# One transfer and a row-wise copy for the weights of each expert in a mixture-of-experts kernel

## Chip, cores and metric

The kernel runs on one core of one Trainium2 chip. The metric is the device time of one execution in microseconds (us); lower is better.

## What is computed

The reference takes 64 images (3 x 96 x 96) and 64 texts of 128 tokens. It cuts each image into 36 patches, embeds and normalises them, joins them with the text (164 tokens of 128 channels an image), and runs two blocks with residuals: attention with rotary positions, then a second block of attention and a mixture of experts. The experts are where the change lies. Cut to that:

```python
probs = softmax(x2 @ wr)                       # 64 experts, 10496 tokens
gate_v, gate_i = top_k(probs, 2)
buf[e, slot] = x2 of the tokens that chose e   # capacity 656 an expert
h = gelu(einsum('ech,ehf->ecf', buf, w1) + b1) # 128 -> 512
y = einsum('ecf,efh->ech', h, w2) + b2         # 512 -> 128
out = x + sum over both choices of gate * y
```

All arithmetic is in float32. Each expert has w1 of 128 x 512 and w2 of 512 x 128, 256 KB each, and b2 of 128 values.

## The kernel before

Everything is written out by hand for five engines with semaphores. Three stages follow each other: patches and embedding, the two attention layers with the routing (tokens are scattered by GpSimd into `slots_x` in device memory, sorted by expert), and the experts; a short last stage gathers, weights and adds the results. The experts' stage goes over blocks of 128 slots. There are 228 blocks (`BLOCKS_MAX`), four to an iteration of the loop (`RING`), 57 iterations; tables made on the chip (`block_tables`) say which expert and which rows a block has, and blocks past the last real one do the same work on empty rows.

For each block `block_order` (L380) sets the same order on all engines:

- ScalarE's queue loads the block's 128 rows of 516 B from `slots_x` into one of four buffers `ex` (`load_rows`, L926, issued by `following_rows`, L944). ScalarE first waits there for `number_used`, that is until GpSimd has read the row numbers out of the buffer that is to be filled again.
- TensorE turns the rows (L780), VectorE copies the turned rows out of PSUM (L1479).
- VectorE copies the expert's w1 out of the ring `wring` into one of two tiles `w1c`, in four runs of columns (`copy_slots`, L1472 to L1479).
- TensorE makes the first product in four parts (L787), ScalarE applies bias and GELU to each part (`hidden`, L936, L941).
- TensorE makes the second product, with w2 read straight from the ring (L794). VectorE adds b2 (`results_before`, L1485).
- GpSimd takes the row numbers (`row_numbers`, L1092) and writes the result rows with an indirect DMA (`write_rows`, L1098).

The weights have a ring of eight experts, `wring`, with w1 in columns 0 to 511 and w2 in columns 512 to 1023 of each slot. The queue of SyncE fills it: `load_weights` (L457) issues three transfers an expert: w1 (L460), w2 (L461) and b2 broadcast to 128 partitions (L463). `landed` (L465) waits for them and counts up `weights_ready`, for which VectorE waits ahead of its copy. The first eight experts are loaded while the routing ends; each later one is issued when the expert that held its slot is done (`ey_ready` against the table `end_u`), and `landed` follows three experts behind. In w1 as the host passes it, column 4q + f belongs to position q of part f, since the host's b1 and w2 put four neighbouring hidden units on one partition. So the copy reads every fourth column:

```python
dve.tensor_copy(w1c[p % 2].rearrange("p (f q) -> p f q", f=FC),
                wring[:, bass.ds(look[0], 1), 0:F].rearrange("p o (q f) -> p (o f) q", f=FC))
```

Of the kernel before, what the change touches and what calls it, by code (L numbers as in the profile page):

```python
# [29 lines left out]
H = 128  # L30
# [3 lines left out]
E = 64  # L34
F = 512
FC = F // 128
# [19 lines left out]


def program(nc, x, txt, w_tok, b_tok, ln_g, ln_b, moves, ident_d, tri, rope, w_qk0, b_qk0, w_v0, b_v0,
            w_o0, w_qk1, one_row, w_v1, w_o1, g1, be1, g2, be2, w_r, w1, b1, w2, b2, out):
    with ExitStack() as ctx:  # L60
        def sb(name, shape, dt=F32):
            return ctx.enter_context(nc.sbuf_tensor(name, shape, dt))
# [1 line left out]
        def sem(name):  # L64
            return ctx.enter_context(nc.semaphore(name))
# [71 lines left out]
        wring = wide[:, 0:2 * WRING * F].rearrange("p (b w) -> p b w", b=WRING)  # L137
        w1c = [wide[:, (2 * WRING + i) * F:(2 * WRING + i + 1) * F] for i in range(2)]
# [149 lines left out]
        weights_in = [sem(f"weights_in{p}") for p in range(4)]  # L288
# [36 lines left out]
        def c2(n, a):  # L325
            return n * 2 + (a + 1)
# [8 lines left out]
        def n2(it, p):  # L335
            return it * 2 + (p + 1)

        def settled(eng):

            eng.sem_inc(waits_passed, 1)  # L340
# [68 lines left out]
        def first(n):  # L409
            return isinstance(n, int) and n == 0  # L410
# [3 lines left out]
        @block.sync  # L414
        def _(sp):
            for s in fin_out:
                sp.sem_inc(s, 32)
            for dst, src in patch_consts:
                sp.dma_start(dst, src).then_inc(patch_consts_in, 16)


            def load_patches(m, i):
                for b in range(GRP):
                    sp.dma_start(xs[i][b * NP:(b + 1) * NP, :, :, :],
                                 x[bass.ds((m * 2 + i) * GRP + b, 1)].rearrange("b c (i y) w -> (b i) c y w", y=16)
                                 ).then_inc(xs_in[i], 16)

            for i in range(2):
                load_patches(0, i)
            for dst, src in consts:  # L430
                sp.dma_start(dst, src).then_inc(consts_in, 16)
            with sp.Fori(0, B // GRP // 2 - 1) as m:
                for i in range(2):
                    sp.wait_ge(patch_rows, n2(m, i) + 1)
                    load_patches(m + 1, i)

            def load_image(p, image):
                sp.dma_start(hin[p][0:IMG, 0, :], tokens[image, :, :].rearrange("o n c -> (o n) c")).then_inc(hin_in[p], 16)
                sp.dma_start(hin[p][IMG:HALF, 0, :], txt[image, 0:HALF - IMG, :].rearrange("o n c -> (o n) c")
                             ).then_inc(hin_in[p], 16)  # L440
                sp.dma_start(hin[p][:, 1, :], txt[image, HALF - IMG:TXT, :].rearrange("o n c -> (o n) c")
                             ).then_inc(hin_in[p], 16)

            sp.wait_ge(tok_out, 16 + 16)
            for p in range(2):
                load_image(p, bass.ds(p, 1))
            sp.wait_ge(tok_out, 16 * 4 + 16)
            with sp.Fori(0, B // 2 - 1) as n:
                for p in range(2):
                    sp.wait_ge(h_ready[p], c2(n, 0))  # L450
                    load_image(p, bass.ds(n * 2 + (2 + p), 1))


            for p in range(2):
                sp.wait_ge(h_ready[p], c2(B // 2 - 1, 1))

            def load_weights(m, b):  # L457
                e = bass.ds(m * WRING + b, 1)
                done = weights_in[b % 4]
                sp.dma_start(wring[:, b, 0:F], w1[e, :, :].rearrange("o h f -> (o h) f")).then_inc(done, 16)  # L460
                sp.dma_start(wring[:, b, F:2 * F].rearrange("p (f h) -> p f h", h=H),  # L461
                             w2[e, :, :].rearrange("o (q c) h -> (o q) c h", c=FC)).then_inc(done, 16)
                sp.dma_start(b2r[:, b, :], b2[e, :].broadcast_to([128, H])).then_inc(done, 16)  # L463

            def landed(m, b):  # L465
                sp.wait_ge(weights_in[b % 4], m * 96 + 48 * (b // 4 + 1))
                sp.sem_inc(weights_ready, 1)

            for b in range(WRING):
                load_weights(0, b)  # L470
                if b >= 3:
                    landed(0, b - 3)
            sp.wait_ge(table_step, 13)
            with sp.Fori(0, E // WRING - 1) as m:
                for b in range(WRING):
                    done = sp.value_load(end_u[0:1, bass.ds(m * WRING + b, 1)], min_val=3, max_val=BLOCKS_MAX + 2)
                    sp.wait_ge(ey_ready, done)
                    settled(sp)
                    load_weights(m + 1, b)
                    if b >= 3:  # L480
                        landed(m + 1, b - 3)
                    else:
                        landed(m, b + WRING - 3)
            for b in range(WRING - 3, WRING):
                landed(E // WRING - 1, b)


            with sp.Fori(0, B // 8) as it:
                for p in range(BUFS):
                    sp.wait_ge(fin_ready, it * BUFS + (p + 1 + BUFS))  # L490
                    o = out.rearrange("b (t q) c -> q (b t) c", t=2)
                    for q0, q1 in PARTS:
                        sp.dma_start(o[q0:q1, bass.ds(it * 16 + 4 * p, 4), :], fin[p][q0:q1, :, :]).then_inc(fin_out[p], 16)
            for p in range(BUFS):
                sp.wait_ge(fin_out[p], 32 * (B // 8) + 32)
# [618 lines left out]
        def _(dve):  # L1114
# [357 lines left out]
            def copy_slots(m, p, look):  # L1472
                dve.wait_ge(weights_ready, look[2])
                if not (first(m) and p < 2):
                    dve.wait_ge(h_ps, m * 16 + (4 * p - 4))
                dve.tensor_copy(w1c[p % 2].rearrange("p (f q) -> p f q", f=FC),  # L1476
                                wring[:, bass.ds(look[0], 1), 0:F].rearrange("p o (q f) -> p (o f) q", f=FC))
                dve.wait_ge(eT_ps, m * 4 + p + 1)
                dve.tensor_copy(eT[p % 2][:, :], ps[:, p % 2, 0:128]).then_inc(eT_ready, 1)  # L1479

# [7 lines left out]
            def looked_up(m, p):  # L1488
# [7 lines left out]

            block_order(dve, lambda m: [lambda p=p: looked_up(m, p) for p in range(RING)],
                        copy_slots, lambda m, p, look: None, results_before)
            results_before(BLOCKS_MAX // RING, 0, (0, 0))

# [20 lines left out]
def host_layout(i):  # L1521
# [3 lines left out]
    f = {k: np.asarray(v) for k, v in i.items()}  # L1525
    a = {"x": f["x"], "txt": f["txt"]}


    w = np.zeros((3, 16, 16, H), np.float32)
# [48 lines left out]
    def heads_in(wt):  # L1578
# [8 lines left out]
    a["w_v1"], a["w_o1"] = f["L0_ffn_wv"], heads_in(f["L0_ffn_wo"])  # L1587
    a["g1"], a["be1"] = f["L0_ffn_ln1_g"][:, None], f["L0_ffn_ln1_b"][:, None]
    a["g2"], a["be2"] = f["L0_ffn_ln2_g"][None], f["L0_ffn_ln2_b"][None]
    a["w_r"], a["w1"], a["w2"], a["b2"] = f["L0_ffn_wr"], f["L0_ffn_w1"], f["L0_ffn_w2"], f["L0_ffn_b2"]  # L1590
    a["b1"] = f["L0_ffn_b1"].reshape(E, 128, FC).transpose(1, 0, 2)
    return {k: np.ascontiguousarray(v) for k, v in a.items()}


_ORDER = ["x", "txt", "w_tok", "b_tok", "ln_g", "ln_b", "moves", "ident_d", "tri", "rope", "w_qk0", "b_qk0",
          "w_v0", "b_v0", "w_o0", "w_qk1", "one_row", "w_v1", "w_o1", "g1", "be1", "g2", "be2", "w_r", "w1", "b1",
          "w2", "b2"]


# [13 lines left out]
```

## Time and profile before

| | |
|---|---|
| median of 3 runs | 2530.44 us (2528.11 to 2534.95) |
| the profiled execution, its own time | 2536.24 us |
| span of its profile | 2534.4 us |
| granted TensorE clock, mean | 0.955 |
| busy: TensorE products, VectorE, GpSimd, ScalarE | 85%, 69%, 60%, 42% |
| experts' stage (first copy of weights to the last block) | about 1931 to 2447 us |

A profile is of one execution. Each row names an engine (PE is TensorE's products, PEld its weight loads, DVE VectorE, ACT ScalarE, POOL GpSimd, SP SyncE; SPq, ACTq and DVEq are sequencers and queues), a line of the kernel as L and its number, and the tiles written and read. A busy share over the whole span is a mean over stages that are bound by different things, so the stages are looked at apart.

### The profile page before, as it was taken

To read this page: it belongs to the slowest core of one execution; us is meant where nothing else is said; L and a number is where in the kernel's file an instruction comes from. 1 tells how busy PE (TensorE), PEld (TensorE's weight loads), DVE (VectorE), ACT (ScalarE), POOL (GpSimd) and SP (SyncE) were. 2 spreads that over 40 slices of the span, in tenths; PEclk is the share of its full clock that TensorE was granted. 3 is DMA by queue.
4 is the path that set the end of the run, shared out by engine and by line. 5 is a ranking of instruction groups with operands and counts; after the bars stand their busy time and mean duration, and the time that the engine had idled before them with its cause. 6 is when DMAs were issued, how large, how long until landed. Compare 5 with 4: busy or idle time off the path is not lost.

```text
span 2534.4 us, 64610 instructions
## 1 busy us (share of the span) xinstructions
PE 2146.2 (85%) x19438; PEld 1778.7 (70%) x19439; DVE 1756.9 (69%) x4852; ACT 1059.5 (42%) x2481; POOL 1509.9 (60%) x1835
## 2 busy tenths in 40 slices
PE   4539999999999999999999999999995999999950
PEld 3427777777777777777777777777774888899950
DVE  3446787778777777777787777778774444455558
ACT  0004444444444444444444444444442545555530
POOL 0233666666666666666666666666664656566640
PEclk9769999999999999999999999999997999999985
DMA  7891000000000000000000000000004565411136
GB/s 168 201 192 42 16 16 16 20 12 12 13 15 18 14 12 12 12 11 16 9 9 11 11 13 12 9 11 10 11 14 149 166 186 156 141 39 32 32 78 194
DMA packets 182305, 133.69 MB, mean 53 GB/s; under 512 B 42986, under 2 KB 161413, under 8 KB 182276
## 3 DMA queue, kind: packets, MB, share of 16 engines
q10 hardware_dynamic: 89760, 62.00, 10.3%
q1 hardware_dynamic: 55908, 59.26, 7.8%
q0 software_dynamic: 36608, 12.07, 2.6%
q8 instruction: 15, 0.25, 0.0%
q14 instruction: 14, 0.11, 0.0%
HBM read 79.67 MB, written 68.51 MB: 58 GB/s over the span
## 4 chain that ended last, share of the span: by engine, by line
PE 58%; DVE 18%; issue 8%; POOL 4%; ACT 3%; DMA 3%; SPq 2%; ACTq 2%; DVEq 1%; POOLq 0%
PE ps L573 14%; PE ps L787 7%; PE ps L582 6%; PE ps L635 6%; PE ps L794 6%; PE ps L650 4%; PE ps L616 3%; PE ps L594 3%; ACT big L835 3%; PE ps L643 2%; PE ps L585 2%; DMA big<-slots_x 2%; DVE rc L1310 2%; DVE sums L1301 2%; POOL rs L1011 2%
## 5 line engine op out<-in xcount | busy, mean ns | idle before, releaser
L573 PE MATMUL ps<-qm,wide 128*82 128x164 f32 x4096 | 668.3, 306 | 13.7 <-DVE qm L1344 10.5
L573 PEld LDWEIGHTS ps<-qm,wide 128*82 128x82 f32 x4096 | 551.2, 152 | 37.3 <-issue 22.5
L835 ACT ACTIVATE big<-ps 82x656 f32<-82x656 f32 x512 | 364.7, 712 | 412.6 <-PE ps L573 408.0
L1224 DVE TENSOR_REDUCE mx<-ps 82x4 f32<-82x656 f32 x512 | 411.8, 835 | 61.0 <-PE ps L616 49.2
L1046 POOL DMA_INDIRECT slots_x<-x,scu x256 | 366.8, 1433 | 101.5 <-issue 101.5
L1098 POOL DMA_INDIRECT choice_y<-big,eu x228 | 264.2, 1159 | 187.6 <-DVE big L1485 86.0
L941 ACT ACTIVATE big<-ps,b1c 128x128 f32<-128x128 f32 x912 | 261.1, 368 | 243.7 <-PE ps L787 160.8
L1065 POOL TENSOR_TENSOR qk<-wide 128x656 f32<-128x656 f32 x64 | 143.5, 2242 | 273.8 <-DVE wide L1322 273.8
L787 PE MATMUL ps<-big,wide 128*128 128x128 f32 x1824 | 255.6, 284 | 20.2 <-ACT big L941 17.1
L787 PEld LDWEIGHTS ps<-big,wide 128*128 128x128 f32 x1824 | 230.4, 194 | 30.9 <-ACT big L941 27.0
L794 PE MATMUL ps<-wide,big 128*128 x1824 | 250.7, 281 | 0.3
L862 ACT ACTIVATE wide<-qk 32x328 f32<-32x328 f32 x512 | 242.0, 473 | 9.9 <-POOL qk L1065 3.9
L1476 DVE COPY wide<-wide 128x512 f32 x228 | 143.4, 629 | 143.3 <-issue 88.6
L794 PEld LDWEIGHTS ps<-wide,big 128*128 128x128 f32 x1824 | 223.7, 193 | 7.9 <-issue 3.2
L635 PE MATMUL ps<-big,va 82*32 82x164 f32 x4096 | 183.5, 308 | 21.4 <-ACT big L835 17.9
L650 PE MATMUL ps<-wo,oT 128*82 128x128 f32 x1024 | 139.9, 280 | 62.6 <-DVE oT L1350 62.5
L650 PEld LDWEIGHTS ps<-wo,oT 128*82 128x82 f32 x1024 | 115.1, 152 | 87.8 <-DVE oT L1350 87.8
L616 PE MATMUL ps<-qkb 16*82 16x164 bf16 x2048 | 154.0, 246 | 11.6 <-DVE qkb L1330 1.8
L1322 DVE TENSOR_TENSOR wide<-ps,ropet 128x656 f32<-128x656 f32 x128 | 105.9, 827 | 80.4 <-PE ps L585 79.0
L635 PEld LDWEIGHTS ps<-big,va 82*32 82x32 f32 x4096 | 113.3, 109 | 56.6 <-ACT big L835 39.6
L616 PEld LDWEIGHTS ps<-qkb 16*82 16x82 bf16 x2048 | 75.7, 110 | 108.5 <-issue 28.3
L1001 POOL TENSOR_TENSOR rs<-ve,mhalf 82x2 f32<-82x2 f32 x192 | 139.3, 726 | 16.0
(178 smaller groups left out, 3432.8 us busy)
## 6 DMA issues: line engine op xcount, KB each, us to landing
wide<-in_w SPq DMA_DIRECT2D x128, 256.0 KB
slots_x<-zeros ACTq DMA_DIRECT2D x4, 5289.0 KB, 54.3
big<-slots_x ACTq DMA_DIRECT2D x228, 64.5 KB
choice_y<-zeros ACTq DMA_DIRECT2D x32, 328.0 KB
store<-in_x SPq DMA_DIRECT2D x64, 108.0 KB
big<-choice_y ACTq DMA_DIRECT2D x16, 320.0 KB
wide<-choice_y ACTq DMA_DIRECT2D x16, 320.0 KB
slots_x<-x,scu POOLq DMA_INDIRECT x256, 3.7
```

The source lines that it names most:

```text
L573: ins = pe.matmul(bank(p, j, HALF, g * N, (g + 1) * N), keys[p][:, j, g, s * HALF:(s + 1) * HALF], qm[p][:, g, :], start=True, stop=True)
L616: ins = pe.matmul(bank(p, j, HALF, g * N, (g + 1) * N), qkb[p][r:r + HD, g, s * HALF:(s + 1) * HALF], qkb[p][r:r + HD, 2 + g, :], start=Tr ...
L635: ins = pe.matmul(ps[32 * j:32 * j + 32, 4 * p, g * N:(g + 1) * N], va[p][:, s, 4 * g + j, :], pT[p][:, s, 2 * j + g, :], start=(s == 0), ...
L650: ins = pe.matmul(bank(p, 2, HALF, t * H, (t + 1) * H), oT[p][:, g, t * HALF:(t + 1) * HALF], (wo0 if a == 0 else wo1)[:, g, :], start=(g ...
L787: pe.matmul(ps[:, 2 + f, 0:128], w1c[p % 2][:, f * 128:(f + 1) * 128], eT[p % 2][:, :], start=True, stop=True).then_inc(h_ps, 1)
L794: ins = pe.matmul(ps[:, 6 + p % 2, 0:128], hT[p % 2][:, f, :], wring[:, bass.ds(b, 1), F + f * H:F + (f + 1) * H].rearrange("p o h -> p (o ...
L835: act.activation(pT[p][:, s, 4 * half:4 * half + 4, :].rearrange("p (b g) n -> p b (g n)", b=2), R[p][0:HALF, 2 * half:2 * half + 2, 0:2 * ...
L862: ins = act.activation(keys[p][32 * j:32 * j + 32, j, :, :], qk[p][32 * j:32 * j + 32, 2:4, :], ACT.Identity)
L941: act.activation(hT[p % 2][:, f, :], ps[:, 2 + f, 0:128], ACT.Gelu_apprx_tanh, bias=b1c[:, bass.ds(look[0], 1), f]).then_inc(gelu_done, 1)
L1046: pool.indirect_dma_start(slots_x[0:SLOTS, :], bass.IndirectOffsetOnAxis(ap=scu[p][:, t, k:k + 1], axis=0), x2[p][:, t, k, :], None, bound ...
L1098: pool.indirect_dma_start(choice_y[:, :], bass.IndirectOffsetOnAxis(ap=eu[p][:, 0:1], axis=0), ey[p][:, :], None, bounds_check=CHOICES - 1 ...
L1224: dve.tensor_reduce(mx[p][:, s, :].rearrange("p (g j r) -> p j g r", g=2, j=4)[:, b:b + 2, :, HD], R[p][0:HALF, b:b + 2, 0:2 * N].rearrang ...
```

## The change

The host joins w1 and w2 of an expert into one array `w12` of 64 x 128 x 1024. In the w1 half it sorts the columns so that each part's 128 columns lie side by side. One transfer of 512 KB loads both halves, and the semaphore counts of `landed` follow (two transfers an expert in place of three). The copy of w1 into `w1c` reads 512 neighbouring columns and writes the same tile as before. The transfer of b2, the products and all else stay.

```diff
             def load_weights(m, b):
                 e = bass.ds(m * WRING + b, 1)
                 done = weights_in[b % 4]
-                sp.dma_start(wring[:, b, 0:F], w1[e, :, :].rearrange("o h f -> (o h) f")).then_inc(done, 16)
-                sp.dma_start(wring[:, b, F:2 * F].rearrange("p (f h) -> p f h", h=H),
-                             w2[e, :, :].rearrange("o (q c) h -> (o q) c h", c=FC)).then_inc(done, 16)
+                sp.dma_start(wring[:, b, :], w12[e, :, :].rearrange("o q w -> (o q) w")).then_inc(done, 16)
                 sp.dma_start(b2r[:, b, :], b2[e, :].broadcast_to([128, H])).then_inc(done, 16)
 
             def landed(m, b):
-                sp.wait_ge(weights_in[b % 4], m * 96 + 48 * (b // 4 + 1))
+                sp.wait_ge(weights_in[b % 4], m * 64 + 32 * (b // 4 + 1))
                 sp.sem_inc(weights_ready, 1)
...
-                dve.tensor_copy(w1c[p % 2].rearrange("p (f q) -> p f q", f=FC),
-                                wring[:, bass.ds(look[0], 1), 0:F].rearrange("p o (q f) -> p (o f) q", f=FC))
+                dve.tensor_copy(w1c[p % 2], wring[:, bass.ds(look[0], 1), 0:F].rearrange("p o w -> p (o w)"))
...
+    a["w12"] = np.concatenate([f["L0_ffn_w1"].reshape(E, H, 128, FC).transpose(0, 1, 3, 2).reshape(E, H, F),
+                               f["L0_ffn_w2"].reshape(E, 128, FC * H)], 2)
```

## Rows read from the trace of the kernel before

**Rows 1.** Windows: blocks' stretches, all engines (time, busy and count, clock, DMA, GB/s)
```profile
core 0: us, PE busy (x) PEld busy (x) DVE busy (x) ACT busy (x) POOL busy (x), PEclk, DMA share, GB/s
1946.00:2214.00 268.00, 245.52 (x1968) 230.91 (x1967) 130.53 (x348) 132.34 (x463) 162.83 (x233) 0.98 0.57 167
2214.00:2440.00 226.00, 215.16 (x1816) 208.25 (x1815) 115.90 (x318) 121.45 (x426) 148.24 (x213) 1.00 0.15 36
```

**Rows 2.** Windows of L780 alone: one turn of rows a block
```profile
1946.00:2214.00 268.00, 33.05 (x116) 16.45 (x115) 0.98 0.57 167
2214.00:2440.00 226.00, 29.22 (x107) 15.38 (x107) 1.00 0.15 36
```

**Rows 3.** Chain of waits, 1946 to 2214 us: first, longest, shortest, last of fifteen
```profile
1951.57 3.90 DMA big<-slots_x
1961.31 4.67 DMA big<-slots_x
...
2159.82 2.63 DMA big<-slots_x
2206.92 4.36 DMA big<-slots_x
```

**Rows 4.** Chain of waits, 1946 to 2214 us: shares by line
```profile
by line: PE ps L787 24.8%; PE ps L794 22.1%; DMA big<-slots_x 20.6%; issue 14.2%; PE ps L780 4.6%; ACT big L941 2.7%; ACTq L405 2.0%; POOL eu L1092 2.0%; DVE big L1485 2.0%; ACTq L927 1.6%; DVE wide L1476 0.5%; ACTq L393 0.4%; DVEq L1485 0.
```

**Rows 5.** Timeline of one iteration past the last load of weights
```profile
2334.31 0.28 DVE L1485 TENSOR_TENSOR big<-ps,big 128x128 f32<-128x128 f32 x1
...
2335.07 0.64 DVE L1476 COPY wide<-wide 128x512 f32 x1 [0.48 <-issue]
2335.14 0.34 ACTq L927 DMA_DIRECT2D big<-slots_x  x1
2335.47 1.16 POOL L1098 DMA_INDIRECT choice_y<-big,eu  x1 [0.49 <-issue]
...
2336.21 0.28 DVE L1485 TENSOR_TENSOR big<-ps,big 128x128 f32<-128x128 f32 x1
...
2336.66 0.23 POOL L1092 TENSOR_SCALAR eu<-big 128x1 uint32<-128x1 f32 x1
...
2337.06 0.34 ACTq L927 DMA_DIRECT2D big<-slots_x  x1
2337.36 1.05 POOL L1098 DMA_INDIRECT choice_y<-big,eu  x1 [0.47 <-issue]
2337.46 0.64 DVE L1476 COPY wide<-wide 128x512 f32 x1 [0.97 <-PE ps L787]
2337.47 0.14 PEld L780 LDWEIGHTS ps<-ident,big 128*128 128x128 f32 x1
...
2338.74 0.88 ACT L941 ACTIVATE big<-ps,b1c 128x128 f32<-128x128 f32 x3 [1.82 <-PE ps L794]
...
2339.16 1.26 PE L787 MATMUL ps<-big,wide 128*128 128x128 f32 x8 [0.41 <-ACT big L941]
```

**Rows 6.** The same timeline: a write that begins inside a copy
```profile
2333.15 0.63 DVE L1476 COPY wide<-wide 128x512 f32 x1 [0.54 <-issue]
2333.48 1.23 POOL L1098 DMA_INDIRECT choice_y<-big,eu  x1 [1.13 <-DVE big L1485]
```

**Rows 7.** Waits, 1937 to 2440 us: TensorE, and VectorE for weights
```profile
PE ps L787 <- ACT big L941: 17.1, 40, 2.0
DVE wide L1476 <- SPq L467: 5.0, 8, 1.0
```

**Rows 8.** Groups by line and shape, VectorE (count, busy us, mean ns, idle before)
```profile
L1476 DVE COPY wide<-wide 128x512 f32 x228 | 143.4, 629 | 143.3 <-issue 88.6 <-PE ps L787 49.8 <-SPq L467 5.0
L1138 DVE COPY store<-store 96x768 f32<-96x768 f32 x24 | 11.6, 550 | 34.4 <-DMA store<-in_x 34.4
L1287 DVE TENSOR_SCALAR before<-before 82x128 f32<-82x128 f32 x1 | 0.2, 214 | 0.0
```

**Rows 9.** Timeline of SyncE's queue in a run of loads
```profile
2076.77 0.33 SPq L460 DMA_DIRECT2D wide<-in_w  x1
2077.20 0.38 SPq L461 DMA_DIRECT2D wide<-in_w  x1
2077.77 0.33 SPq L463 DMA_DIRECT2D big<-in_b  x1
2079.08 0.33 SPq L460 DMA_DIRECT2D wide<-in_w  x1
```

**Rows 10.** DMA queues and issues, 1946 to 1974 us (packets, MB, share of 16 engines)
```profile
q1 hardware_dynamic: 4320, 5.90, 65.8%
q10 hardware_dynamic: 1584, 0.73, 13.2%
...
wide<-in_w SPq DMA_DIRECT2D x20, 256.0 KB
big<-slots_x ACTq DMA_DIRECT2D x12, 64.5 KB
```

**Rows 11.** Chain of waits: what stands between the routing and the first block
```profile
1930.50 6.07 issue
```

More of the change, by code:

```diff
@@ L58, in program @@
 def program(nc, x, txt, w_tok, b_tok, ln_g, ln_b, moves, ident_d, tri, rope, w_qk0, b_qk0, w_v0, b_v0,
-            w_o0, w_qk1, one_row, w_v1, w_o1, g1, be1, g2, be2, w_r, w1, b1, w2, b2, out):
+            w_o0, w_qk1, one_row, w_v1, w_o1, g1, be1, g2, be2, w_r, w12, b1, b2, out):
     with ExitStack() as ctx:
@@ L1589, in host_layout @@
     a["g2"], a["be2"] = f["L0_ffn_ln2_g"][None], f["L0_ffn_ln2_b"][None]
-    a["w_r"], a["w1"], a["w2"], a["b2"] = f["L0_ffn_wr"], f["L0_ffn_w1"], f["L0_ffn_w2"], f["L0_ffn_b2"]
+    a["w_r"], a["b2"] = f["L0_ffn_wr"], f["L0_ffn_b2"]
+    a["w12"] = np.concatenate([f["L0_ffn_w1"].reshape(E, H, 128, FC).transpose(0, 1, 3, 2).reshape(E, H, F),
+                               f["L0_ffn_w2"].reshape(E, 128, FC * H)], 2)
     a["b1"] = f["L0_ffn_b1"].reshape(E, 128, FC).transpose(1, 0, 2)
@@ L1595 @@
 _ORDER = ["x", "txt", "w_tok", "b_tok", "ln_g", "ln_b", "moves", "ident_d", "tri", "rope", "w_qk0", "b_qk0",
-          "w_v0", "b_v0", "w_o0", "w_qk1", "one_row", "w_v1", "w_o1", "g1", "be1", "g2", "be2", "w_r", "w1", "b1",
-          "w2", "b2"]
+          "w_v0", "b_v0", "w_o0", "w_qk1", "one_row", "w_v1", "w_o1", "g1", "be1", "g2", "be2", "w_r", "w12", "b1",
+          "b2"]
 def kernel(**inputs):
```

## The prediction

> **What bounds the kernel now.** The change touches only the experts' stage, so I first cut it by windows. In 1946 to 2214 us the DMA engines are 57% busy, in 2214 to 2440 us 15% [rows 1]: the second stretch has no weights to load any more, and in it a block costs 226 us / 107 = 2.112 us [rows 2]. The first has 116 blocks [rows 2], which at that price would take 245.0 us; it takes 268. So **23.0 us** of that stretch are lost while weights are loaded. All the rest of the span lies outside the reach of the change. TensorE's granted clock is 0.98 and 1.00 in the two stretches [rows 1], its upper level of 2.4 GHz, so the loss is not one of clock.
>
> The chain of waits tells what the 23 us are. In the first stretch it goes through a transfer of rows 15 times, each 2.6 to 4.7 us long [rows 3], together 20.6% of 268 us, or 55 us [rows 4]; VectorE's copy of the weights has 0.5% of it [rows 4]. Per event the loss is 23.0 / 15 = 1.5 us. The rows are late because they share the DMA engines with weights.
>
> Without weights, TensorE sets the pace, but for one gap at the end of each iteration. The timeline shows who makes it [rows 5]. GpSimd's write at 2335.47 ends at 2336.63; `eu` follows at 2336.66 and ends at 2336.89; 0.17 us later ScalarE's queue issues its load of rows, at 2337.06; behind that come the loop's end and the look-up of the next experts, the GELU at 2338.74, and the first product at 2339.16, for which TensorE stood idle 0.41 us. Over the stage TensorE waits for GELU 40 times, 17.1 us in all [rows 7].
>
> **The change, part by part.**
>
> *The copy.* It takes 629 ns now [rows 8]. Two other VectorE operations with one float32 input in SBUF give a line: 550 ns for 768 elements and 214 ns for 128 [rows 8], so (550 - 214) / 640 = 0.525 ns an element. For 512 elements side by side that makes 214 + 384 x 0.525 = **416 ns**, 213 ns less; the ends are 629 (the stride cost nothing) and 269 (0.525 x 512 with no fixed part). I take 416, since the operation with 768 elements is a copy too. 228 x 0.213 = 48.6 us fall off VectorE, and nearly all of it is worth nothing: the copy stands ahead of the copy of the turned rows, which then waits for TensorE anyway, and TensorE's own work covers both. If that cover were gone, the 48.6 us would count in full; it stays.
>
> *GpSimd's write beside the copy.* A write that begins inside a copy takes longer: the one at 2335.47 begins 0.24 us before the copy ends and takes 1.16 us, the one at 2333.48 0.30 us before and takes 1.23 [rows 5, 6]; the one at 2337.36, begun 0.10 us ahead of its copy, takes 1.05 [rows 5]. So GpSimd is held, and a copy that ends 0.213 us sooner frees it: 0.11 us for the write of 2335.47, 0.18 for that of 2333.48. The first is on the path of the gap above. Each write starts 0.87 or 0.88 us after the end of VectorE's sum L1485 (2334.59 to 2335.47, 2336.49 to 2337.36 [rows 5]), so its start does not move, and the gap shrinks by 0.11 us: 40 x 0.11 = **-4.4 us**; ends 0 and -17.1 (all of that wait). The second frees the load of rows at 2335.14, which has least time of the four (the turn that needs it, the second after it, begins at 2337.47, 2.33 us later [rows 5]); where rows are late this is worth 15 x 0.18 = **-2.7 us**, ends 0 and -2.7.
>
> The Trainium skill, "SBUF — State Buffer", section on who interferes with whom, says that a VectorE copy in a two-port mode locks GpSimd out of a port pair that both share, and that this starves indirect DMAs of descriptors. The trace agrees, with 1.16 and 1.23 us against 1.05. Read alone, that rule would speak against a copy made fast by the two-port mode; here the lock is there already, and gets shorter.
>
> *One issue less on SyncE's queue.* In a run of loads an expert takes 2.31 us of that queue, and w2's issue has 2077.77 - 2077.20 = 0.57 us of it [rows 9]. So the queue could go down to 1.74 us. The engines can't follow as far: 65.8% of 28 us for ten experts is 1.84 us an expert [rows 10]. The period falls by 0.47 us or 20%, and if the loss goes with the time that loads take, it falls by 20% of 23.0 = **-4.7 us**. Ends: 0 (the same weights meet the same rows, only closer together) and -23.0. VectorE's wait for weights, 5.0 us in 8 times [rows 7], lies inside these ends. Nothing else is queued on SyncE in this stage, and `landed` counts the same bytes. The eight first experts land while the chain waits 6.07 us for scattered rows [rows 11], so sooner weights there cost and give nothing; without that cover the saving would be 8 x 0.57 = 4.6 us.
>
> *Rows larger by two.* The same bytes go in pieces of 4 KB in place of 2 KB. Of the 1.84 us an expert, 512 of 576 KB are w1 and w2: 1.64 us an engine, in 16 pieces of 0.102 us now and 8 of 0.204 then. A load of rows has 8 pieces an engine. If the engine takes the two queues in turn, piece by piece, a load that meets weights all along lands 8 x 0.102 = 0.82 us later than now. Weights hold the engines 65.8% of such a stretch [rows 10], so I take 0.54 us for each of the 15 events: **+8.1 us**. Ends: 0 (bytes alone count) and +24.6 (the full 0.82 us, and twice as many events, since the loads lie denser). GpSimd's result rows share the engines too; their delay lies in the same ends.
>
> Sum: -4.4 - 2.7 - 4.7 + 8.1 = **-3.7 us**. Made against the profiled execution's own 2536.24 us that is 2532.5; that execution lay 5.8 us above the median of the runs, so from the median it is 2530.44 - 3.7 = **2526.7 us**. A measurement of this kernel tells about 0.3%, 7.6 us, from no change, so the forecast is: no difference that can be told.
>
> **Rivals.**
>
> *Faster.* The rows' lateness goes mostly away, because the loads of weights are over sooner and start fewer stalls. For it: the events are few (15), each near the point where it would vanish (the load with least time has 2.33 us, the events last 2.6 to 4.7), so a little less suffices. Against it: the bytes stay. With half of 23.0 us gone and 7.1 us from GpSimd's writes, the time would be 2530.4 - 18.6 = 2512 us. Chance 0.35, with all cases in which the gains add to over 7.6 us.
>
> *Slower.* The rows wait behind longer pieces of weights. Place: the load of rows issued with 2.33 us to go. Price: 0.82 us a load. The gains above are 11.8 us, so it decides from 14 loads at the full price, and it would be measured as slower from (11.8 + 7.6) / 0.82 = 24. For it: 15 events now and denser loads. Against it: a run of loads gets shorter by up to a fifth. With 30 loads and only GpSimd's 7.1 us against it: 2530.4 + 24.6 - 7.1 = 2548 us. Chance 0.19. "DMA: Bandwidth & Descriptors" of the Trainium skill, section on queues, rings and completion order, has a rule for this: an engine goes round its queues packet by packet, and a packet is many descriptors. By it the rows would wait for a whole transfer's share of an engine, 1.64 us after the change and 0.82 before, so the same 0.82 us a load.
>
> *The copy doesn't get faster.* If 629 ns is not the stride's doing, the writes stay as they are, and -4.7 + 8.1 leaves +3.4: 2534 us. Inside "no difference"; about 0.08 of it.
>
> **How the numbers follow.** No difference (within 7.6 us of 2530.4) 0.46, faster 0.35, slower 0.19. The range is 2510 to 2542: its lower end takes in the faster case, its upper end 21 loads at the full price against half of the gains (21 x 0.82 - 5.9 = 11.3 us); beyond lie the ends at which one cause takes all. The likeliest case alone has 2523 to 2538.
>
> **What would show it.** Right: the copy at about 416 ns; no write of GpSimd above about 1.1 us in the late stretch, and TensorE's gap there 0.30 us in place of 0.41, so 2.085 us a block; SyncE's period near 1.84 us in a run of loads; 12 to 18 events of late rows, each a little longer. Wrong: if the loss in the stretch with weights is under 12 us the faster case holds, if it is over 40 the slower. If the late stretch alone moves by more than 0.2 us an iteration, the gap had another cause than the one write.

## The result, and the profile after

The changed kernel takes **2551.99 us** (median of 4 runs, 2545.73 to 2553.81) where the kernel before, run beside it, takes 2529.28 us. The ratio is **1.0088**, 95% interval 1.0055 to 1.0121: slower by 0.9%, some 22 us, where no difference was forecast. The profiled execution of after is its fastest (2545.73 us) and that of before lay above its median (2536.24 us), so the two traces are 9.5 us apart, not 22.

The groups of the page by line, count, busy us and mean ns, and the timeline of a late iteration, answer to rows 5, 6 and 8.

```profile
L1096 POOL DMA_INDIRECT choice_y<-big,eu x228 | 240.3, 1054 | 223.1 <-DVE big L1482 118.8 <-issue 93.8 <-DMA choice_y<-big,eu 9.8
L1474 DVE COPY wide<-wide 128x512 f32 x228 | 97.6, 428 | 143.7 <-issue 92.4 <-PE ps L785 51.3
```

```profile
2332.65 1.26 PE L785 MATMUL ps<-big,wide 128*128 128x128 f32 x8 [0.30 <-ACT big L939]
...
2336.26 0.28 DVE L1482 TENSOR_TENSOR big<-ps,big 128x128 f32<-128x128 f32 x1
...
2337.03 0.43 DVE L1474 COPY wide<-wide 128x512 f32 x1 [0.49 <-issue]
2337.42 1.05 POOL L1096 DMA_INDIRECT choice_y<-big,eu  x1 [0.67 <-issue]
...
2338.50 0.23 POOL L1090 TENSOR_SCALAR eu<-big 128x1 uint32<-128x1 f32 x1
...
2338.90 0.34 ACTq L925 DMA_DIRECT2D big<-slots_x  x1
...
2341.00 1.26 PE L785 MATMUL ps<-big,wide 128*128 128x128 f32 x8 [0.30 <-ACT big L939]
```

In this late stretch everything went as forecast. The copy takes 428 ns. The write still starts 0.88 us after VectorE's sum (2336.54 to 2337.42), but now as its copy ends, and takes 1.05 us. TensorE's gap is 0.30 us where it was 0.41 [rows 5], and an iteration takes 2341.00 - 2332.65 = 8.35 us. Before, the product that follows the one at 2339.16 [rows 5] by an iteration is this one, 8.47 us later:

```profile
2347.63 1.26 PE L787 MATMUL ps<-big,wide 128*128 128x128 f32 x8 [0.42 <-ACT big L941]
```

The loss lies in the stretch with weights. Windows, and the turns of rows in them (here to 2228 us, as the last load is issued at 2225.6 us):

```profile
core 0: us, PE busy (x) PEld busy (x) DVE busy (x) ACT busy (x) POOL busy (x), PEclk, DMA share, GB/s
1946.00:2214.00 268.00, 234.79 (x1876) 221.55 (x1875) 103.76 (x331) 127.00 (x443) 142.04 (x222) 0.97 0.53 156
2214.00:2440.00 226.00, 216.07 (x1814) 207.81 (x1813) 100.25 (x319) 120.84 (x424) 136.79 (x214) 1.00 0.19 47
```

```profile
core 0: us, PE busy (x) PEld busy (x), PEclk, DMA share, GB/s
1946.00:2228.00 282.00, 33.43 (x115) 16.64 (x115) 0.98 0.55 159
```

In the same 268 us TensorE does 10.7 us less work than before (234.79 against 245.52 [rows 1]), and the DMA engines move 156 GB/s against 167. The 115 blocks would take 115 x 8.35 / 4 = 240.1 us without weights, and take 282: **41.9 us are lost**. The same working gives 268 - 116 x 8.47 / 4 = 22.4 us for before. So the loss grew by 19.5 us, the shorter iterations give back 57 x 0.12 = 6.8, and 12.7 us should be left. The traces show 9.5; a missing matmul record (one block is 2.1 us) and the start of the stage (its first load of rows is issued at 1934.6 us before and at 1932.7 after, and between 1929.6 in e2 and 1940.6 in e13) can make up the difference. The granted clock of 0.97 and 0.98 is at its upper level of 2.4 GHz, as before (0.98), so this is not a loss of clock.

The chain of waits after, from 1946 to 2260 us, 46 us more than in rows 3 and 4: the first, the longest, the shortest and the last of 19 transfers of rows, and the shares by line.

```profile
1946.63 5.16 DMA big<-slots_x
...
2048.89 5.61 DMA big<-slots_x
...
2157.68 3.47 DMA big<-slots_x
...
2223.12 3.86 DMA big<-slots_x
```

```profile
by line: DMA big<-slots_x 27.5%; PE ps L785 20.7%; PE ps L792 16.4%; issue 13.4%; PE ps L778 4.1%; ACT big L939 3.6%; ACTq L405 3.6%; ACTq L925 2.7%; DVE big L1482 2.3%; POOL eu L1090 1.9%; ACTq L393 0.8%; ACTq L939 0.6%; ACTq L936 0.5%; DV
```

The transfers of rows make 27.5% of 314 us, 86 us, where they made 55 us before. Of the four loads of an iteration the first, second, third and fourth stand in it 4, 5, 5 and 5 times; before, 4, 5, 5 and 1 times. So the late loads are not mainly the third ones, which have the least time (2.33 us [rows 5]); in a second run of the change (e12, below) the third make 8 of 20.

Waits in 1937 to 2236 us (total us, times, longest), before and then after:

```profile
PE ps L780 <- DMA big<-slots_x: 13.5, 16, 1.8
DVE wide L1476 <- SPq L467: 5.0, 8, 1.0
PEld ps L780 <- DMA big<-slots_x: 2.3, 3, 1.2
```

```profile
PE ps L778 <- DMA big<-slots_x: 31.1, 28, 3.1
...
PEld ps L778 <- DMA big<-slots_x: 4.9, 7, 1.1
```

TensorE waits 36.0 us for rows where it waited 15.8: 20.2 us more, close to the 19.5 us just found. The weights are early: VectorE's wait for them (5.0 us) is gone. SyncE's queue after (rows 9 of before):

```profile
2046.80 0.34 SPq L460 DMA_DIRECT2D wide<-in_w  x1
2047.33 0.33 SPq L461 DMA_DIRECT2D big<-in_b  x1
2048.76 0.33 SPq L460 DMA_DIRECT2D wide<-in_w  x1
2049.29 0.33 SPq L461 DMA_DIRECT2D big<-in_b  x1
2050.60 0.33 SPq L460 DMA_DIRECT2D wide<-in_w  x1
```

An expert takes 1.84 us of it (2048.76 to 2050.60), as forecast. That is among the shortest; the median of the periods under 3.5 us, which leaves out SyncE's longest waits, fell much less, from 2.42 to 2.31 us. The longest wait for rows in the chain, 5.61 us, begins in the middle of these issues.

### The profile page after: what moved, and what is told of

Read it like the earlier page. It is cut to its first block, busy times and chain, and to the rows that moved or that the text cites. A ratio compares the mean times of both kernels' runs of the same rounds, so it can differ in the third digit from the quotient of the medians.

```text
span 2543.3 us, 64490 instructions
## 1 busy us (share of the span) xinstructions
PE 2141.8 (84%) x19438; PEld 1775.4 (70%) x19439; DVE 1717.5 (68%) x4852; ACT 1059.4 (42%) x2481; POOL 1485.3 (58%) x1835
## 4 chain that ended last, share of the span: by engine, by line
PE 54%; DVE 18%; issue 8%; DMA 6%; POOL 5%; ACT 4%; SPq 3%; ACTq 2%; DVEq 1%; POOLq 0%
PE ps L571 15%; PE ps L580 6%; PE ps L633 6%; PE ps L785 6%; PE ps L648 4%; PE ps L792 4%; DMA big<-slots_x 3%; PE ps L614 3%; ACT big L833 3%; PE ps L592 3%; PE ps L641 2%; PE ps L583 2%; DVE rc L1308 2%; DVE sums L1299 2%; POOL rs L1009 2%
## 5 line engine op out<-in xcount | busy, mean ns | idle before, releaser
L571 PE MATMUL ps<-qm,wide 128*82 128x164 f32 x4096 | 668.0, 306 | 13.6 <-DVE qm L1342 10.5
L571 PEld LDWEIGHTS ps<-qm,wide 128*82 128x82 f32 x4096 | 550.8, 152 | 37.2 <-issue 22.4
L1096 POOL DMA_INDIRECT choice_y<-big,eu x228 | 240.3, 1054 | 223.1 <-DVE big L1482 118.8
L1474 DVE COPY wide<-wide 128x512 f32 x228 | 97.6, 428 | 143.7 <-issue 92.4
L1476 DVE COPY big<-ps 128x128 f32<-128x128 f32 x228 | 66.6, 292 | 164.7 <-PE ps L778 159.2
```

Source lines behind the costliest of these rows:

```text
L571: ins = pe.matmul(bank(p, j, HALF, g * N, (g + 1) * N), keys[p][:, j, g, s * HALF:(s + 1) * HALF], qm[p][:, g, :], start=True, stop=True)
L1096: pool.indirect_dma_start(choice_y[:, :], bass.IndirectOffsetOnAxis(ap=eu[p][:, 0:1], axis=0), ey[p][:, :], None, bounds_check=CHOICES - 1 ...
```

## The experiments

One transfer for both matrices changes three things at once, and each gives a theory of why rows are late. **Share**: the part of one transfer that an engine works through doubles, from 16 to 32 KB (16 engines). **Piece**: its pieces are 4 KB and not 2 KB. **Pace**: SyncE has an issue less and asks for the next expert sooner. The kernels were each timed beside the kernel before (medians of before 2531 to 2533 us), e1 to e4, e5 to e8, e9 to e12 and e13 to e16 each on a chip of their own; waits are those of TensorE for rows in 1937 to 2236 us, of one profiled execution, and the period is the shortest in a run of loads:

| run | transfers, piece, period | median us | ratio, 95% interval | waits us |
|---|---|---|---|---|
| e1 | two, 2 KB, 2.31 | 2524.64 | 0.9969, 0.9951 to 0.9986 | 10.6 |
| e16 (e1 again) | two, 2 KB, 2.31 | 2525.80 | 0.9975, 0.9962 to 0.9988 | 11.2 |
| e15 | two, 2 and 2.5 KB, 1.86 | 2526.75 | 0.9971, 0.9958 to 0.9983 | 14.6 |
| e13 | one, 2 KB, 2.41 | 2537.07 | 1.0016, 1.0005 to 1.0028 | 23.1 |
| e5 | one, 2 KB, 2.68 | 2536.92 | 1.0017, 1.0000 to 1.0034 | 23.8 |
| e3 | one, 2 KB, 1.88 | 2543.38 | 1.0034, 1.0018 to 1.0050 | 34.1 |
| e14 | one, 4 KB, 2.32 | 2542.52 | 1.0034, 1.0023 to 1.0046 | 33.0 |
| e4 | one, 4 KB, 2.64 | 2541.53 | 1.0036, 1.0021 to 1.0051 | 30.8 |
| e12 (the change again) | one, 4 KB, 1.83 | 2551.89 | 1.0076, 1.0055 to 1.0097 | 36.9 |
| e2 (copy of before) | one, 4 KB, 1.85 | 2555.92 | 1.0088, 1.0066 to 1.0110 | 35.8 |

**e1 and e2: the two halves of the change.** e1 sorts the columns and copies in a row, with the three transfers of before:

```diff
-                dve.tensor_copy(w1c[p % 2].rearrange("p (f q) -> p f q", f=FC),
-                                wring[:, bass.ds(look[0], 1), 0:F].rearrange("p o (q f) -> p (o f) q", f=FC))
+                dve.tensor_copy(w1c[p % 2], wring[:, bass.ds(look[0], 1), 0:F].rearrange("p o w -> p (o w)"))
```

> The sorted columns and the row-wise copy alone; w1 and w2 keep a transfer each, in 2 KB pieces. All theories: an iteration of the late stretch takes 8.355 us as in the changed kernel (8.475 before), the copy 428 ns, GpSimd's writes 1.054 us. 57 iterations times 0.12 us is 6.8 us less than before, ratio 0.997, and the loss beside the loads stays near the 24 us of before. If the sorted copy itself makes the rows late (theory Copy), the loss would be near 42 us and the ratio 1.004.

e2 has the one transfer of the change, with unsorted columns and the copy of before.

> The one transfer alone, with columns unsorted and the old strided copy. If the transfer alone makes the rows late: the median of the changed kernel plus the 6.8 us that the copy gave, so some 29 us above before, ratio 1.012; late iterations of 8.475 us, loss near 42 us. Theory Copy: ratio 1.000.

Waits in 1937 to 2236 us, of e1 and of e2:

```profile
DVE wide L1476 <- SPq L467: 9.7, 15, 1.0
PE ps L780 <- DMA big<-slots_x: 9.2, 16, 1.2
...
PEld ps L780 <- DMA big<-slots_x: 1.4, 2, 0.7
```

```profile
PE ps L778 <- DMA big<-slots_x: 32.9, 20, 3.1
...
PEld ps L778 <- DMA big<-slots_x: 2.9, 5, 1.0
```

The copy alone gains 0.31% (e16, the control again, 0.25%), 6.3 to 7.8 us, as expected, and rows are waited for less than before. The transfer alone costs 0.88%, 0.0088 x 2531.16 = 22.3 us. So the whole loss is the transfer's. The two add up to some 15 us, where the change itself measured 19 (e12) to 22, and e2 stayed under the 1.012 expected of it; e2 and e12 differ by 0.12%, within their intervals, so the times don't show what the copy gains beside the transfer. The traces, of one execution each, do: from the first load of rows of the experts' stage to the last (issues of L927, L925 after) it takes 504.1 us before, 493.6 in e1 and 528.2 in e2. These add to 517.7, and the change has 514.8 and 518.8 (e12).

**e3 to e6: piece and share, first tries.** e3 is the change with w1 and w2 stacked as rows of their own, so that the one transfer has pieces of 2 KB.

```diff
-                sp.dma_start(wring[:, b, :], w12[e, :, :].rearrange("o q w -> (o q) w")).then_inc(done, 16)
+                sp.dma_start(wring[:, b, :].rearrange("p (s w) -> p s w", s=2),
+                             w12[e, :, :, :].rearrange("o s q w -> q (o s) w")).then_inc(done, 16)
```

> Sorted copy, one transfer for both halves, but the array holds the halves apart, so the transfer goes in 16 pieces of 2 KB an engine in place of 8 of 4 KB. Theory Piece (a row waits behind larger pieces): the loss falls back to 24 us, ratio 0.997. Theory Pace (SyncE has one issue less, so loads follow each other sooner and lie denser beside the rows): the loss stays near 42 us, ratio 1.009. Theory Share (an engine drains a whole transfer's share before it turns to the rows): the share is as large as in the changed kernel, ratio 1.009 too.

e4 is the change with b2 loaded in two halves, so that an expert has three issues again (the count in `landed` follows); e5 has e3's transfer with e4's halves.

```diff
-                sp.dma_start(b2r[:, b, :], b2[e, :].broadcast_to([128, H])).then_inc(done, 16)
+                for q in (0, 64):
+                    sp.dma_start(b2r[q:q + 64, b, :], b2[e, :].broadcast_to([64, H])).then_inc(done, 16)
```

> The changed kernel with its 4 KB pieces, but b2 in two transfers of 64 partitions each, so that SyncE again has three issues an expert with the same bytes. Theory Pace: the period goes back to 2.3 us, the loss to 24 us, ratio 0.997. Theories Piece and Share: loss near 42 us, ratio 1.009.

> One transfer for both halves in 2 KB pieces as in e3, and b2 in two transfers as in e4: pieces small, SyncE's period slow again (2.6 us, as in e4), only a transfer's share of an engine is large (32 KB in place of 16). If piece size and pace each make half of the loss, both causes are gone here and the ratio is that of e1, 0.997. Theory Share: the ratio stays near 1.0035, as in e3 and e4, which have the large share in common.

Against the changed kernel (e12), pieces of 2 KB at its pace (e3) save 0.42%, and three issues at its pieces (e4) 0.40%; neither interval meets e12's. Both together (e5) reach 1.0017, still above e1. No theory alone had forecast e3 or e4, which each lie between the two values expected. So by these runs Piece and Pace both count where one transfer carries both matrices, and something is left that neither explains.

e6 splits the 512 KB by partitions, 64 and 64, to halve the share with pieces of 4 KB:

> 4 KB pieces in two transfers of 64 partitions, b2 in one: three issues an expert, the share of a transfer 16 KB an engine as before, only the pieces are large. Theory Piece: as e4, ratio 1.0035. Theory Share: as e1, 0.997.

It took 2544.75 us, 1.0058 (1.0038 to 1.0078), over both expectations, but it is no clean test: by the trace's packets a piece of 4 KB took 286 ns in these half-wide transfers, where it took 159 ns (median) in the changed kernel.

**e10 to e12: pace by landing.** e10 is the changed kernel with `landed` one expert behind in place of three, so that SyncE, having issued an expert, waits only for the one ahead of it before it goes on; e12 is the change again, and e11 is e1 with e4's halves of b2, four issues an expert.

```diff
-                if b >= 3:
-                    landed(0, b - 3)
+                if b >= 1:
+                    landed(0, b - 1)
...
-                        landed(m, b + WRING - 3)
-            for b in range(WRING - 3, WRING):
+                        landed(m, b + WRING - 1)
+            for b in range(WRING - 1, WRING):
```

> The changed kernel with SyncE one expert behind in place of three, and nothing else: 4 KB pieces and one transfer stay, but two experts' weights are never in flight together. Theory Pace: the part of the loss that the saved issue made goes, some 13 us, ratio near 1.003 as in e4. If only a transfer's share and piece count: ratio as the changed kernel, 1.006 to 1.009.

> e1 with b2 in two transfers of 64 partitions, four issues an expert: the control for e4 and e5, which both have these halves. If the halves cost nothing: as e1, 0.997, and then the whole step from e1 to e5 (0.997 to 1.002) belongs to the one transfer, theory Share. If the halves cost (more of SyncE's time, transfers on half of the partitions): 1.000 to 1.002, and e5 tells nothing of Share.

> The changed kernel once more, beside the others on one chip: 1.009 by its four runs; 1.005 to 1.007 if e2, which has its transfers without the faster copy and came to 1.009, is the better guide.

e10 took 2550.47 us, 1.0074 (1.0053 to 1.0096), the same as e12, though the median of its periods under 3.5 us went up to 2.61 us (2.14 in e12). That spoke against Pace, and against e4. But the edit does not do what its expectation says: the wait comes after the next issue, so two experts' weights can still be on the way at once, and its shortest period is still 1.87 us. e11 took 2530.16 us, 0.9989 (0.9976 to 1.0002): its period of 3.11 us makes VectorE wait 28.0 us for weights (23 times), and it lies between its two expectations, so halves of b2 cost something of their own, and e4 and e5 carry that too.

**e13 to e16: one thing at a time.** A third issue of 16 rows x 32 B that nobody reads brings the period back without touching b2: e13 adds it to e3, e14 to the changed kernel.

```diff
+        small = sb("small", [16, WRING, 8])
...
+                sp.dma_start(small[:, b, :], w_r[0:16, 0:8]).then_inc(done, 16)
...
-                sp.wait_ge(weights_in[b % 4], m * 64 + 32 * (b // 4 + 1))
+                sp.wait_ge(weights_in[b % 4], m * 96 + 48 * (b // 4 + 1))
```

> One transfer for both matrices in pieces of 2 KB (e3, 1.0034), and a third issue an expert, of 16 rows of 32 B that nobody reads, so that SyncE's period goes back to about 2.3 us with b2 loaded whole. It differs from e1 (0.9969) only in that the two matrices are one transfer. Share (an engine works through its part of one transfer before it turns to the rows): no better than e3, 1.002 to 1.004, TensorE waits over 25 us for rows in the stretch with weights. Pace (weights asked for sooner): like e1, 0.995 to 0.999, under 16 us of waits. Piece (size of the pieces): like e1 as well.

> The changed kernel (pieces of 4 KB, one transfer) with the same small third issue; period about 2.3 us. It differs from e13 in the size of the pieces alone, and from the changed kernel in the period alone. Piece: slower than e13 by 0.3% or more. Pace: 1.003 or less. Share alone: like e13, 1.002 to 1.004. If neither pace nor share counts for anything, it stays at 1.0076, with some 35 us of waits for rows.

e15 is e1 with b2 spread over 128 partitions by the host and joined to w2: two transfers of 256 and 320 KB, and no third issue.

```diff
-                sp.dma_start(wring[:, b, F:2 * F].rearrange("p (f h) -> p f h", h=H),
-                             w2[e, :, :].rearrange("o (q c) h -> (o q) c h", c=FC)).then_inc(done, 16)
-                sp.dma_start(b2r[:, b, :], b2[e, :].broadcast_to([128, H])).then_inc(done, 16)
+                sp.dma_start(wring[:, b, F:], w2[e, :, :].rearrange("o q w -> (o q) w")).then_inc(done, 16)
```

> The sorted copy, with w1 and w2 as two transfers as before the change, and b2 joined to w2's array by the host, ready on all 128 partitions: two issues an expert in place of three, period about 1.9 us, pieces of 2 KB and 2.5 KB, 64 KB more an expert from device memory but no broadcast. Pace: slower than e1 by as much as e3 is, 1.002 to 1.004, over 25 us of waits for rows. Share: like e1 or a little above, 0.996 to 1.000, under 16 us of waits.

> e1 again, as the control on the same chip. All theories: 0.995 to 0.999, 9 to 14 us of waits for rows, late iteration 8.35 us.

Waits in 1937 to 2236 us, of e16, e15, e13 and e14 in this order:

```profile
PE ps L780 <- DMA big<-slots_x: 9.6, 20, 1.3
DVE wide L1476 <- SPq L467: 7.5, 12, 1.0
PEld ps L780 <- DMA big<-slots_x: 1.6, 4, 0.6
```

```profile
PE ps L779 <- DMA big<-slots_x: 11.3, 22, 1.2
...
PEld ps L779 <- DMA big<-slots_x: 3.3, 7, 0.9
```

```profile
PE ps L781 <- DMA big<-slots_x: 20.3, 24, 1.7
...
PEld ps L781 <- DMA big<-slots_x: 2.8, 4, 0.8
```

```profile
PE ps L780 <- DMA big<-slots_x: 26.7, 24, 2.3
...
PEld ps L780 <- DMA big<-slots_x: 6.3, 9, 1.1
```

And SyncE's queue in e15, an expert in 2049.19 - 2047.31 = 1.88 us:

```profile
2047.31 0.33 SPq L461 DMA_DIRECT2D wide<-in_w  x1
2047.83 0.33 SPq L462 DMA_DIRECT2D wide<-in_w  x1
2049.19 0.33 SPq L461 DMA_DIRECT2D wide<-in_w  x1
```

The table now reads as a ladder from e16 to the changed kernel. The waits rise with it, but each is from one execution (those of e3, e13 and e14 took 8.3, 4.7 and 8.5 us more than the medians), so the verdicts rest on the ratios. Of the expectations, e13 came far over those of Pace and Piece and a little under that of Share; e14 lies in Share's, a little over Pace's, and less over e13 than Piece asked; e15 met Share's.

- **One transfer in place of two** (Share), e16 to e13: 0.9975 to 1.0016, +0.41% or 10 us, intervals apart, at nearly one period; the tiny third issue rides along.
- **Piece**, e13 to e14: to 1.0034, +0.18%, with intervals that overlap a little; at the faster pace (e3 to e12) +0.42%, intervals apart.
- **Pace**, e14 to e12 (on two chips): to 1.0076, +0.42%, intervals apart. With 2 KB (e13 to e3) +0.18%, intervals overlapping. With **two** transfers (e16 to e15) no cost is seen: 0.9975 and 0.9971, at 1.86 us. But e15 also has no transfer of b2, and SyncE's transfers take 33.9% of the engines' time in 1937 to 2236 us where e16's take 35.7%, which could hide a small one.

So the joined transfer is the cause; longer pieces and, by e14 and e12, the quicker queue add to it; two transfers stood the same pace without harm that could be seen. Two things stay open. With one transfer the second half is also asked for 0.57 us sooner [rows 9]; that could not be taken apart from the share on one queue. And why e10 gained nothing: its bursts still begin with two issues 1.87 to 1.99 us apart, which would fit, but that was not tried by itself.

**e7 to e9: is there more to gain?** From e1: `landed` one behind (e7), pieces of 1 KB (e8, each matrix in two halves by columns), both (e9).

> e1 with SyncE waiting for the transfers one expert behind in place of three, so that the next expert's weights are only asked for when the last have landed: a slower pace than before, some 3.3 us an expert. Theory Pace: still fewer late rows, loss below 20 us, ratio 0.993 to 0.995. If pace is not a cause: loss as in e1, 0.997, or worse where weights then come too late for blocks of one-block experts (VectorE waits for weights).

> e1 with w1 and w2 each in pieces of 1 KB (16 an engine and transfer), three issues, the same share. Theory Piece: rows wait behind half as much each time, loss below e1's 21 us by up to 10 us, ratio 0.993 to 0.996. Theory Share: the share's time is the same or a little longer (more pieces), ratio 0.997 to 0.998.

> e7 and e8 together: sorted copy, w1 and w2 in separate transfers of 1 KB pieces, SyncE one expert behind. If both gave something: ratio 0.993 to 0.995. If each only stood near e1 by chance: 0.996 to 0.997.

The waits of e7 and e9 too come after the next issue, so e7's period is 2.31 us at the shortest and 2.57 in the median, not the 3.3 that was expected. They took 2519.97, 2520.10 and 2523.74 us, ratios 0.9962 (0.9942 to 0.9982), 0.9960 (0.9944 to 0.9976) and 0.9955 (0.9940 to 0.9970), with waits for rows of 7.9, 7.0 and 6.0 us. All beat both kernels; none can be told from e1.

## Why the prediction was wrong

- **What bounds the kernel, and the copy's own steps: right, the sum of the copy's two terms in part by luck.** The copy was forecast at 416 ns and took 428. The write, now 1,054 ns in the mean, no longer stretches inside a copy; the gap is 0.30 us as forecast, and TensorE's clock and the late stretch show no other change. The two terms, -4.4 and -2.7, make -7.1 us; e1 and e16 measured -7.8 and -6.3. But the first counted 40 gaps of 0.11 us, and 57 iterations shorter by 0.12 make 6.8 us by themselves; the second took all 15 late loads to be the third of an iteration, of which the chain before has 5. The Trainium skill, "SBUF — State Buffer", section "Who interferes with whom", makes the port pair shared by VectorE and GpSimd an exclusive lock; the trace agrees, as writes that began inside the long copy took 1.16 and 1.23 us [rows 5, 6] and none in the iteration shown after takes over 1.06. In the other order the trace shows no such block: the copy at 2337.46, begun 0.10 us into a write, took 0.64 us [rows 5], where the mean is 629 ns [rows 8].
- **"One issue less on SyncE's queue", -4.7 us: no gain, and with one transfer a loss.** The shortest period did fall, to 1.84 us, but the median of those under 3.5 us only to 2.31 (2.14 in e12) from 2.42. With two transfers a shorter period showed no gain (e15 against e16), and with one transfer of 4 KB pieces it costs 0.42%, about 11 us (e14 to e12). The step took the loss to go with the time for which weights are on the way; it named "the same weights meet the same rows, only closer together" as an end worth 0, and did not let that end go above 0. That the loss goes instead with how little room the weights leave for rows would fit these runs, but was not measured, and e10, as dear as e12 at a longer median period, does not yet fit.
- **"Rows larger by two", +8.1 us: mis-sized.** The step priced the size of the pieces alone, +0.54 us a late load, and kept the 15 events. At the old pace the steps e16 to e13 and e13 to e14 measure the whole as 0.41% + 0.18%, about 15 us, inside the term's ends of 0 and +24.6. Most of that, some 10 us, came from making the two matrices one transfer, which the term had no price for, and not from the size of a piece. In the chain an event cost 22.4 / 15 = 1.5 us before and costs 41.9 / 19 = 2.2 after: +0.7 us, between the value taken and the full 0.82. But there are four events more, at the whole 2.2 us each. So the growth of 19.5 us splits into 15 x 0.7 = 10.5 and 4 x 2.2 = 8.8; that divides what was measured and tests nothing.
- **Together** the two terms made +3.4 us for the transfer, and e2 measured +22.3. The range ended at 2542 because its upper end allowed 21 x 0.82 = 17.2 us for late rows, with 5.9 us of gains against them. The copy did gain that much alone (6.3 to 7.8 us); it was the transfer that cost more than the end allowed, and 2551.99 us lies 10 us beyond it.
- **The rival "Slower" comes nearest**, 2548 us with chance 0.19. Its price a load nearly holds (0.7 us against 0.82), and so does its mark in the profile (a loss over 40 us). Its place does not: it named the load with 2.33 us to go, and only 5 of the 19 late loads are that one (8 of 20 in e12). Nor does its count, 19 events in the chain where it needed 24: it left out that an event which was none before costs all of its wait, not just the surcharge. And its cause, longer pieces, is the smaller part at the old pace (0.18% against 0.41%).
- The rule that it cites there, from "DMA: Bandwidth & Descriptors" of the Trainium skill, section on queues, rings and completion order (an engine drains a packet of many descriptors from one queue before it turns to the next), fits the largest step: rows wait longer when one transfer gives an engine 16 pieces of 2 KB in place of 8 (e13 against e16). Read alone it would make 16 pieces of 2 KB and 8 of 4 KB the same; e3 against e12 shows that they are not.
- The rival "Faster" fell: the weights came sooner (VectorE's 5.0 us of waits are gone), and there were more late loads of rows, 19 for 15, not fewer. "The copy doesn't get faster" fell with the 428 ns.
- One row was read for more than it says: the 6.07 us of rows 11, taken as a wait for scattered rows, are "issue" in the chain, time for which it shows no releaser. No term of the sum hangs on it.

## What to carry to other kernels

When a stream of small loads with little slack shares the DMA engines with bulk loads, joining two bulk transfers into one can cost more than the issue that it saves, even if the bytes stay the same, as it did here: ask what the small load must now stand behind, and count also those loads that were just in time before. Here keeping two transfers and only sorting the columns gives 0.9969 and 0.9975, and joining them as well 1.0076 and 1.0088. Where a change bundles a gain on one engine with a rearranged transfer, time the two apart.

## What the runs showed of the hardware that was not expected

- Making two transfers of 256 KB one of 512 KB, with pieces of 2 KB in both and nearly the same period, made the kernel 0.41% slower (0.9975 to 1.0016); TensorE's waits for rows, which come by another queue, went from 11.2 to 23.1 us (e16, e13).
- A quicker issue of weights showed no cost with two transfers an expert (0.9971, e15) and cost 0.4% with one of 4 KB pieces (1.0034 to 1.0076).
- 512 KB split by partitions, 64 and 64, has pieces of 4 KB that take 286 ns each, against 159 ns when one transfer spans 128 partitions (e6).
- A copy of 512 float32 a partition that reads every fourth element takes 629 ns [rows 8], and 428 ns when it reads neighbours.
